# Level products of the delta layer on 64 of 128 columns

**Profiler page.** How to read it: one execution, slowest core, us unless ns; L and a number is a source line. 1 busy time by engine, 2 the same in 40 slices (tenths; PEclk the granted TensorE clock), 3 DMA queues, 4 the chain that set the end, 5 groups by cost and what they waited for, 6 DMA issues and landing times. The chain is left out here.

```text
span 2760.7 us, 28088 instructions
## 1 busy us (share of the span) xinstructions
PE 2186.7 (79%) x9417; PEld 1352.8 (49%) x9417; DVE 1954.2 (71%) x2098; ACT 1225.2 (44%) x2049; POOL 882.6 (32%) x549
## 2 busy tenths in 40 slices
PE   3604879798897988979798882169989999899987
PEld 2303624343343433334343331158778887788876
DVE  6710158878889788888979894767668676686765
ACT  1002456555565655656655551433433334333332
POOL 0063036656565565666666571000000000000000
PEclk7856989899999999999999996579989999899998
DMA  7012233333232332333332224400000000000000
GB/s 260 0 26 76 89 131 116 116 99 121 102 137 102 107 127 88 136 115 109 127 112 106 103 105 101 124 12 12 19 1 19 0 19 8 11 19 0 15 12 5
DMA packets 110232, 206.21 MB, mean 75 GB/s; under 512 B 10489, under 2 KB 87476, under 8 KB 93153
## 3 DMA queue, kind: packets, MB, share of 16 engines
q1 hardware_dynamic: 104288, 195.90, 20.4%
q0 software_dynamic: 5888, 9.61, 1.8%
HBM read 181.72 MB, written 27.26 MB: 76 GB/s over the span
## 5 line engine op out<-in xcount | busy, mean ns | idle before, releaser
L400 POOL TENSOR_TENSOR m_h<-m_h,m_crow 128x1024 f32<-128x1024 f32 x256 | 596.5, 2352 | 481.7 <-DVE m_h L707 298.9
L714 DVE TENSOR_TENSOR_SCAN m_h<-m_dA,m_h 128x1024 f32<-128x1024 f32 x256 | 577.0, 2279 | 193.6 <-ACT m_dA L498 188.7
L644 PE MATMUL m_psY<-m_h,mc_ident 128*128 128x512 f32 x768 | 367.1, 615 | 59.7 <-DVE m_h L720 55.3
L498 ACT ACTIVATE m_dA<-m_delta,m_negA 128x510 f32<-128x510 f32 x512 | 329.8, 679 | 169.9 <-DVE m_h L714 168.7
L707 DVE TENSOR_TENSOR m_h<-m_brow,m_dx 128x2048 f32<-128x2048 f32 x128 | 336.2, 2626 | 3.0 <-PE m_psY L644 2.6
L613 PE MATMUL m_psF<-m_G,mc_wf 128*128 128x512 f32 x640 | 297.8, 612 | 12.4 <-ACT m_Z L509 12.4
L644 PEld LDWEIGHTS m_psY<-m_h,mc_ident 128*128 128x128 f32 x768 | 148.2, 195 | 255.3 <-issue 176.6
L1453 PE MATMUL a_bank<-a_XT,a_M 128*128 128x128 f32 x1536 | 207.7, 289 | 46.9 <-DVE a_XT L1778 46.2
L1628 ACT ACTIVATE a_QT<-a_bank 128x256 f32<-128x256 f32 x192 | 74.6, 389 | 346.4 <-PE a_bank L1453 346.4
L1453 PEld LDWEIGHTS a_bank<-a_XT,a_M 128*128 128x128 f32 x1536 | 193.0, 201 | 66.4 <-DVE a_XT L1778 49.3
L613 PEld LDWEIGHTS m_psF<-m_G,mc_wf 128*128 128x128 f32 x640 | 121.3, 195 | 186.7 <-issue 161.0
(11 more groups left out here) (315 smaller groups left out, 3192.2 us busy)
## 6 DMA issues: line engine op xcount, KB each, us to landing
m_brow<-bc_scratch SPq DMA_DIRECT2D x64, 1024.0 KB, 4.7
m_crow<-bc_scratch SPq DMA_DIRECT2D x64, 1024.0 KB, 4.6
cr_convw<-in_convw SPq DMA_DIRECT2D x1, 5120.0 KB, 21.2
e_w<-in_w SPq DMA_DIRECT2D x16, 256.0 KB, 2.9
slots_scratch<-r_zeros SPq DMA_DIRECT2D x1, 2560.0 KB, 9.7
e_xs<-slots_scratch SPq DMA_DIRECT2D x8, 320.0 KB, 5.0
rows_scratch<-e_ys POOLq DMA_DIRECT2D x8, 320.0 KB, 4.7
xrows<-in_x SPq DMA_DIRECT2D x4, 512.0 KB, 5.4
```

The source lines that it names most:

```text
L400: pool.tensor_tensor(hs, hs, crow[:, g % 2, 2 * k:2 * k + 2, :], ALU.mult).then_inc(hc_done, 1)
L498: ins = act.activation(dA[:, e % 2, n, :, 1:], dr, ACT.Exp, scale=negA[:, r, k:k + 1])
L644: mm = pe.matmul(psY[:, c, :], lhsT=ident[:], rhs=turned(h[:, un % NB, n, :]), start=False, stop=un >= 14 and n == last - 1)
L714: dve.tensor_tensor_scan(hq, dA[:, k].rearrange("p n s l -> p (n s l)"), hq, 0.0, ALU.mult, ALU.add).then_inc(scan_done, 1)
```

**Starting point.**

- median of 3 runs: 2764.74 us (2764.69 to 2767.5)
- profiled execution, its time: 2762.53 us
- its span: 2760.7 us
- mean granted TensorE clock: 0.891
- PE busy: 2186.7 us (79%), 9417 instructions
- DVE busy: 1954.2 us (71%)
- ACT busy: 1225.2 us (44%)
- level products in it: 1536 (M, XT), 1280 (QT, X), 1536 (X, QT) instructions, busy 207.7, 174.8 and 201.3 us by the page's groups

**Computes.**

```python
def _delta_rule(q, k, v, beta):
    def step(S, inp):
        q_t, k_t, v_t, b_t = inp
        kS = jnp.einsum('bhk,bhkv->bhv', k_t, S)
        delta = (v_t - kS) * b_t[..., None]
        S = S + jnp.einsum('bhk,bhv->bhkv', k_t, delta)
        o_t = jnp.einsum('bhk,bhkv->bhv', q_t, S)
        return (S, o_t)
    ...
    _, o = lax.scan(step, S0, (tm(q), tm(k), tm(v), jnp.swapaxes(beta, 0, 1)))
```

**Modification.**

```diff
                             for hd in range(AH):
-                                ins = mm(bank[:, A[s], hd * P:(hd + 1) * P], M[:, s, hd, :], XT[:, s, hd, :])
+                                ins = mm(cols(bank[:, A[s], hd * P:(hd + 1) * P], 1 << k, 1), M[:, s, hd, :], cols(XT[:, s, hd, :], 1 << k, 1))
                             ins.then_inc(s_["q_ready"], 1)
                         for s in range(2):
                             wait("q_out", at(i, ck, 0) * NL + 2 * l + s + 1)
                             if l < NL - 1:
                                 for hd in range(AH):
-                                    mm(bank[:, A[s], hd * P:(hd + 1) * P], QT[:, s, hd, :], X[:, s, hd, :])
+                                    mm(cols(bank[:, A[s], hd * P:(hd + 1) * P], 1 << k, 0), QT[:, s, hd, :], cols(X[:, s, hd, :], 1 << k, 0))
                             for hd in range(AH):
-                                ins = mm(bank[:, C[s], hd * P:(hd + 1) * P], X[:, s, hd, :], QT[:, s, hd, :])
+                                ins = mm(cols(bank[:, C[s], hd * P:(hd + 1) * P], 1 << k, 1), X[:, s, hd, :], cols(QT[:, s, hd, :], 1 << k, 1))
                             ins.then_inc(s_["xx_ready"], 1)
```

**Predicted.** TensorE was taken to set the delta layer's pace, its product spacing set by weight loads. Eight turns at 25 us each, 200 us, minus 1 us for shorter tails, on an unchanged 2763 us gave about 2965 us, range 2757 to 3150.

**After the run.** New time over old: 1.0714, so slower.

| | before | after |
|---|---|---|
| median of the timed runs | 2766.12 us (2764.69 to 2767.55) | 2959.45 us (2956.94 to 2969.99) |
| ratio | | 1.0714, 95% interval 1.0697 to 1.0730 |
| span of the profiled execution | 2760.7 us | 2955.1 us |
| mean granted TensorE clock | 0.891 | 0.824 |

The change makes the kernel 7.1% slower. The instruction count is the same, 28,088, and so are VectorE's and ScalarE's busy times within 3 us. TensorE is busy 201.5 us longer (2388.2 against 2186.7), with half the columns in its level products.

The account below looks back on a forecast made before the run.

Parts of the forecast that it names:

- the columns free nothing: Delta layer's level products: weight loads keep the 0.11 us spacing, so 64 columns save at most 5 us, taken as 1 us.
- the clock is the mover: Delta layer's levels: once fallen to 1.2 GHz, the clock stays low under 64-column products until the next 512-column ones; 200 us.
- Where the time goes: Each of eight delta-layer turns loses its time between 2250.5 and 2284.6, scaled from one turn; 200 us in all.
- 25 us a turn: Estimated loss per delta-layer turn at half clock, allowing for some turns where the clock returns; 8 x 25 = 200 us.
- one stretch of 34 us: From 2250.5 to 2284.6 in a turn, nearly solid TensorE work, forecast to take up to twice as long.
- What the forecast allowed for some turns: Transposes of 128 columns within the 34 us stretch may bring the clock back in some turns; no separate size given.
- that case: The first half of a turn loses its clock too: total near 3200 us; no separate chance given.
- the clock's return before the change: In the turn read before the change, the clock came back only at about 2294.7, inside 512-column products.
- the fall behind the idle stretch: In the turn read before the change, the clock falls to 1.2 GHz after the idle stretch at 2242.

**Why the prediction was right on the time and wrong on where it is lost.**

The forecast was 2965 us, and the kernel took 2959.45 us.

**The main cause** is the granted clock: the delta layer's TensorE runs at 1.2 GHz for about 580 us, where it was about 147 us before the change; the difference, some 433 us, costs half its length at most, 217 us, and the layer is 195 us longer, with the same instructions. With the same 64 columns everywhere but in levels 1 and 2, of which level 2 follows a turn's waits of about 2 us and 3.7 us, the clock came back after 6.8 us and the kernel took 2774.64 us against 2768.79 us of before in the same comparison. With 128 columns in the strided order of the change it took 2767.53 us.

**That the columns free nothing: right.** The forecast was that the 128x128 weight load before each product keeps the spacing, so that 64 columns save about 1 us in all by shorter tails. Products of 128, 64 and 4 columns all follow each other at 0.111 us at full clock, counted by matmul instruction, and at half clock both 128 and 64 columns take 1.91 us for eight. So the columns do not set the spacing; that it is the load, and no other fixed cost of an instruction, fits but no run separates it. The Trainium skill, page "TensorE: Matmul & The Clock Gate", section "LDWEIGHTS (loading the stationary operand)", has the load time go by the stationary operand's columns and not by its rows; its formula gives an estimate of 107 ns for 128. By that rule, the trace's 0.111 us at full clock agrees; at half clock the trace has 0.21 us for a load and product, and the measurement decides. Of the 1 us nothing shows: with the change in levels 3 to 6 alone, 782 us of the layer held the same work as before, 5104 against 5109 instructions and 708.1 against 708.5 us busy.

**That the clock is the mover: right.** The forecast was that chains of 64 columns would not bring back a clock that has fallen. In one turn of the changed kernel, of the eight that the layer repeats, it fell at 2168.6 us, late in a wait of 3.7 us; 64-column products then ran back to back from 2169.7 to 2190.2 at half clock, 20 us, while before the change the chain of 128-column products had the clock back 6.8 us after its fall. The Trainium skill, same page, section "What's actually happening", has the clock set by how busy TensorE has been recently. By that rule, read as work without gaps, these 20 us would have brought the clock back; the trace differs, and the measurement decides.

**Where the time goes: wrong, in errors that offset each other.** The forecast put the whole loss, 25 us a turn, into one stretch of 34 us in the second half of a turn, at half clock until the next 512-column products unless 128-column transposes brought it back in some turns, and kept the first half of the turn at full clock. Three things differ.

- In that stretch the clock came back earlier. In the turn whose clock fell at 2168.6 us it was back at 2192.5, after 23.9 us, as twelve 128-column transposes ended; the clock then stayed full to 2213.0. Only 17.1 us of half clock were added there (23.9 against 6.8). What the forecast allowed for some turns happened in all but the last.
- The low clock at this turn's end lasted longer, 17.0 us against 10.2. In four of the other turns it was not longer; over the eight turns the ends add only some 17 us.
- The first half lost its clock too, 23.9 us where there had been none. It fell just after a wait of 2 us, which 128-column chains had survived in all seven places of the layer. The forecast's own price for that case was near 3200 us, too high: in four of the seven places the clock came back within the half after eight 128-column products, in the other three after about 48 us.

Together that is 64.8 us of half clock in this turn against 17.0, 47.8 us more; the turn takes 136.6 us (from its fall at 2168.6 to the next turn's at 2305.2) against 116.0, 20.6 us more. Summed over the layer's eight turns, as the trace has every fall and return, the forecast's stretches add some 167 us of half clock and the first halves some 253 us: more than half of the added half clock lies where the forecast had none. Over eight turns it is 194 / 8 = 24 us a turn. So the 25 us a turn held as an average, and that was luck: too much in one half and nothing in the other came out even.

The forecast also read the clock's return before the change at 2294.7 us; the clock of 0.78 from 2294 to 2296 puts it at 2294.9, and the 10.2 us goes by that. And it put the fall behind the idle stretch, where the clock of 0.92 from 2242 to 2244 puts it inside, at 2243.7.

**Not the strides.** The columns are strided in SBUF and PSUM, down to runs of two. With 64 columns side by side, in a kernel whose products no longer compute the rule, the time was 3014.38 us, not lower; with all 128 columns in strided order there was no loss (2767.53 us). That the former was still slower than the change goes with 709 us at half clock against 580; what lengthened it there was not settled.

**What to carry to other kernels.**

Before narrowing a product's moving operand, compare the spacing of products of different widths at the same clock: where 4 and 128 columns are equally far apart, as here at 0.111 us, something other than the columns sets the pace (here most likely the weight load) and fewer columns save nothing. Then look at what runs right after each idle stretch of TensorE: thinner products there can leave a fallen clock down for tens of us (20 to 48 here), and a change that removes only idle columns can nearly double the time of the products behind it (eight went from 0.89 to 1.71 us from start to start). If narrow products are wanted for another reason, keep the full width in the first products after an idle stretch, which here gave back all but 6 us.

**What the runs showed that was not expected.**

- With the change, the clock's answer was one-sided: 64-column chains held a full clock that they found (for 23 us from 1837.5 us on, with waits of up to 0.5 us), but did not bring a fallen one back in 20 us. It is no rule: with the 64 columns side by side, and other data, the clock fell in that first chain after a wait of 0.33 us.
- A wait that was harmless between 128-column products was not between 64-column ones: at each of the seven waits of about 2 us, in the first halves of the turns, and after 1.1 us in the last turn of the kernel with the change in levels 3 to 6 alone, the clock fell where it had stayed up before.
- Strides down to two columns in both the moving operand and PSUM cost nothing measurable in these products: ratio 0.9994 (0.9984 to 1.0003) with all 128 columns. What they would cost in products whose spacing goes by their columns, no run here shows.
